# A two-layer graph kernel: written-out start, zeros for TensorE and GpSimd, reordered first copies, last weight tiles bank by bank

### What does this kernel compute?

```python
B, N, D = 8, 2048, 128
# layer 0
h = jnp.maximum(_layernorm(x, axis=-1), 0.0)
x1 = jnp.einsum('bnf,nw->bwf', h, adj)
x2 = 2.0 * jnp.einsum('bnf,nw->bwf', x1, adj) - h
hops = [h, x1, x2, x1, x2]          # both adjacency matrices are adj
x = x + jax.nn.relu(stack(hops) @ Theta1 + bias)
# layer 1
h = jnp.maximum(_layernorm(x, axis=-1), 0.0)
h = jnp.einsum('bnf,fo->bno', h, w)
e = leaky_relu((h @ a_src)[:, :, None] + (h @ a_dst)[:, None, :], 0.2)
e = jnp.where((adj > 0)[None], e, -jnp.inf)
x = x + jnp.einsum('bij,bjo->bio', softmax(e), h)
```

### What does the change do?

- The slots ahead of slot 1 are written out for each engine in an order of its own, instead of coming out of the common loops.
- VectorE makes the identity matrix (a ramp of 32 by five doublings, a transpose of a 32x32 block, a comparison, four copies). GpSimd no longer uses affine_select anywhere; the second block shares the first one's identity.
- TensorE multiplies zeros 14 times before the first transpose. GpSimd runs its comparison once on zeros.
- The copy of Theta goes out second (was fourth), the copies of the adjacency chunks are spread between those of x, and from then on a piece's x is asked for before the stores and masks of its slot.
- The high part of chunks 0 to 2 is made by GpSimd instead of ScalarE.
- The transpose of the second layer's W and the small product with it move from slots 29 and 30 to the start; their results get a PSUM bank of their own.
- In each slot, ScalarE's and VectorE's work for the current piece goes ahead of the split of the chunk three slots on, and the projection's waits for the free banks stand before the matmuls that need them.
- In the last batch entry, the last two weight tiles are multiplied bank by bank (all of bank 0 for both tiles, then bank 1, and so on) instead of tile by tile. The results are stored in four parts of 6, 6, 3 and 1 tiles of 128 rows instead of three, and the wait for these stores stands behind the second block's reading of the flag.

```diff
+FIRST = 3
+WARM = 14
...
+LAST_STORES = ((0, 2), (2, 4), (4, 5), (5, 6))
...
+        zeros = scaled[:, 0:W // D, :].rearrange("p t f -> p (t f)")
...
-            for j in range(4):
-                load_x(j)
-                if j == 2:
-                    sp.dma_start(th[:, :, :], theta.rearrange("(m f) o -> f m o", f=D)).then_inc(theta_in, DMA)
-                    sp.dma_start(bias_b[:, :], bias.partition_broadcast(P)).then_inc(theta_in, DMA)
-            for c in range(Q):
-                load_chunk(c)
+            load_x(0)
+            sp.dma_start(th[:, :, :], theta.rearrange("(m f) o -> f m o", f=D)).then_inc(theta_in, DMA)
+            load_x(1)
+            load_chunk(0)
+            sp.dma_start(bias_b[:, :], bias.partition_broadcast(P)).then_inc(bias_in, DMA)
+            load_x(2)
+            load_chunk(1)
             sp.dma_start(w_ext[:, 0:D], gw).then_inc(w_in, DMA)
             sp.dma_start(a_cols[:, 0:1], a_dst.rearrange("(f a) -> f a", a=1)).then_inc(w_in, DMA)
             sp.dma_start(a_cols[:, 1:2], a_src.rearrange("(f a) -> f a", a=1)).then_inc(w_in, DMA)
+            load_x(3)
+            load_chunk(2)
+            load_chunk(3)
...
+                for j in range(4, JOBS):
+                    if project_slot(j) == c - 1:
+                        load_x(j)
...
-            for k in range(0, NB, 2):
-                sp.wait_ge(part_out, min(NB, k + 2))
-                tiles = slice(k * PER, min(NT, (k + 2) * PER))
+            for first, end in LAST_STORES:
+                sp.wait_ge(part_out, end)
+                tiles = slice(first * PER, min(NT, end * PER))
                 sp.dma_start(out_v[B - 1][:, tiles], x1[1][:, tiles]).then_inc(part_stored, DMA)
-            sp.wait_ge(part_stored, -(-NB // 2) * DMA)
...
-            nc.gpsimd.memset(ident[:, :], 0.0).then_inc(ident_ready, 1)
-            pool.wait_ge(ident_ready, 1)
-            nc.gpsimd.affine_select(out=ident[:, :], in_=ident[:, :], compare_op=ALU.not_equal, fill=1.0,
-                                    base=0, pattern=[[-1, P]], channel_multiplier=1).then_inc(ident_ready, 1)
...
+            def first_high(c):
+
+                pool.wait_ge(a_in[c % RAW_RING], (c // RAW_RING + 1) * DMA)
+                nc.gpsimd.tensor_copy(a_hi[:, c % Q].rearrange("p k c -> p (k c)"),
+                                      a_raw[:, c % RAW_RING, :]).then_inc(first_hi, 1)
...
+            nc.gpsimd.memset(zeros, 0.0).then_inc(zeros_ready, 1)
+            pool.wait_ge(zeros_ready, 1)
+            nc.gpsimd.tensor_scalar(mask[:, 0, :], zeros, 0.0, None, ALU.is_gt).then_inc(zeros_ready, 1)
+
+            high_h(0)
+            pool.wait_ge(zeros_ready, 2)
+            first_high(0)
+            make_mask(0)
+            first_high(1)
+            high_h(1)
+            make_mask(1)
+            first_high(2)
+            make_mask(2)
+            high_h(2)
+            store_z(0)
+            for c in range(3, 6):
+                make_mask(c)
+            for s in range(1, LAST + NT):
...
+            deviation(0)
+            normalise(0)
+            deviation(1)
+            copy_ht(0, PS_T)
+            normalise(1)
+            deviation(2)
+            keep_z2(0)
+            copy_ht(1, PS_T)
+            high_part(0, 0)
+            stage_z1(0)
+            normalise(2)
+            deviation(3)
+            copy_ht(2, PS_T)
+            keep_z2(1)
+            stage_z1(1)
+            high_part(0, 1)
+            normalise(3)
+            deviation(4)
+            high(3)
+            normalise(4)
+            deviation(5)
+            for s in range(1, LAST + NT):
...
+            def sum_thetas():
+
+                dve.wait_ge(theta_in, DMA)
+                nc.vector.tensor_tensor(t_cat[:, 0, :], th[:, 2, :], th[:, 4, :], ALU.add).then_inc(set_up, 1)
...
-                    if last and k >= 2:
-                        add(k - 2)
+                    if last and k >= 1:
+                        add(k - 1)
                 if last:
-                    add(NB - 2)
...
+            nc.vector.memset(ident[:, :], 0.0).then_inc(ident_ready, 1)
+            nc.vector.memset(ramp[:, 0, 0:1], 0.0).then_inc(ramp_ready, 1)
+            for d in range(5):
+                dve.wait_ge(ramp_ready, d + 1)
+                nc.vector.tensor_scalar(ramp[:, 0, 1 << d:2 << d], ramp[:, 0, 0:1 << d], float(1 << d), None,
+                                        ALU.add).then_inc(ramp_ready, 1)
+            dve.wait_ge(ramp_ready, 6)
+            nc.vector.transpose(ramp[:, 1, :], ramp[:, 0, :]).then_inc(ramp_ready, 1)
+            dve.wait_ge(ramp_ready, 7)
+            nc.vector.tensor_scalar(ramp[:, 2, :], ramp[:, 0, :], ramp[:, 1, 0:1], None, ALU.is_equal).then_inc(ramp_ready, 1)
+            dve.wait_ge(ramp_ready, 8)
+            dve.wait_ge(ident_ready, 1)
+            for q in range(P // 32):
+                rows = slice(32 * q, 32 * (q + 1))
+                nc.vector.tensor_copy(ident[rows, rows], ramp[rows, 2, :]).then_inc(ident_ready, 1)
+
+            stats_a(0)
+            norms(0)
+            stats_a(1)
+            sum_thetas()
+            norms(1)
+            low_h(0)
+            stats_a(2)
+            low(0)
+            stage_z0(0)
+            norms(2)
+            dve.wait_ge(w_done, 1)
+            nc.vector.tensor_copy(w_t, ps[:, PS_W, 0:D]).then_inc(set_up, 1)
+            low_h(1)
+            low_part(0, 0)
+            dve.wait_ge(w_done, 2)
+            nc.vector.tensor_copy(w_ext[:, D:D + 2], ps[:, PS_W, 0:2]).then_inc(set_up, 1)
+            stats_a(3)
+            low(1)
+            stage_z0(1)
+            norms(3)
+            low_h(2)
+            low_part(0, 1)
+            stats_a(4)
+            low(2)
+            norms(4)
+            stats_a(5)
+            low(3)
+            stats_a(6)
+            for s in range(1, LAST + NT):
...
-                if s == 30:
-                    dve.wait_ge(w_done, 1)
-                    nc.vector.tensor_copy(w_t, ps[:, PS_T, 0:D]).then_inc(set_up, 1)
-                if s == 31:
-                    dve.wait_ge(w_done, 2)
-                    nc.vector.tensor_copy(w_ext[:, D:D + 2], ps[:, PS_Z2, 0:2]).then_inc(set_up, 1)
...
                 if j > 0:
-                    pe.wait_ge(z2_ready, j)
-                    pe.wait_ge(z1_staged, j)
                     pe.wait_ge(z0_staged, j)
+                else:
+                    pe.wait_ge(set_up, 4)
                 for b in range(HB):
                     nc.tensor.matmul(ps[:, PS_Z0, D * b:D * (b + 1)], ht[:, j % 2, D * b:D * (b + 1)], t_cat[:, 2, :],
                                      start=True, stop=True)
                 pe.wait_ge(ht_lo_ready, j + 1)
+                if j > 0:
+                    pe.wait_ge(z2_ready, j)
+                    pe.wait_ge(z1_staged, j)
+                else:
+                    pe.wait_ge(set_up, 7)
...
-            pe.wait_ge(ident_ready, 2)
-            for s in range(-3, LAST + NT):
-                if s == -2:
-                    pe.wait_ge(set_up, 7)
-                if 0 <= s < LAST:
+            pe.wait_ge(zeros_ready, 1)
+            for _ in range(WARM):
+                nc.tensor.matmul(ps[:, PS_W, 0:P], zeros[:, 0:P], zeros[:, 0:P], start=True, stop=True)
+            pe.wait_ge(ident_ready, 5)
+            transposes(0, PS_T)
+            project_a(0)
+            transposes(1, PS_T)
+            pe.wait_ge(w_in, 3 * DMA)
+            nc.tensor.transpose(ps[:, PS_W, 0:D], w_ext[:, 0:D], ident[:, :]).then_inc(w_done, 1)
+            project_a(1)
+            pe.wait_ge(set_up, 8)
+            nc.tensor.matmul(ps[:, PS_W, 0:2], w_t, a_cols, start=True, stop=True).then_inc(w_done, 1)
+            transposes(2, PS_T)
+            chunk(0)
+            project_a(2)
+            transposes(3, PS_T)
+            for s in range(1, LAST + NT):
+                if s < LAST:
...
-                if s == 29:
-                    pe.wait_ge(w_in, 3 * DMA)
-                    pe.wait_ge(ht_ready, JOBS)
-                    nc.tensor.transpose(ps[:, PS_T, 0:D], w_ext[:, 0:D], ident[:, :]).then_inc(w_done, 1)
-                if s == 30:
-                    pe.wait_ge(set_up, 8)
-                    pe.wait_ge(z2_ready, JOBS)
-                    pe.wait_ge(z1_staged, JOBS)
-                    nc.tensor.matmul(ps[:, PS_Z2, 0:2], w_t, a_cols, start=True, stop=True).then_inc(w_done, 1)
...
+            def bank_by_bank(b, e, slots):
+
+                for u in slots:
+                    pe.wait_ge(w_ready, b * NT + (NG - 1) * NW + (u + 1))
+                for t in range(NT):
+                    col = GC * (t % PER)
+                    for u in slots:
+                        last = nc.tensor.matmul(ps[:, t // PER, col:col + GC], wt[:, u, P * t:P * (t + 1)],
+                                                g[e][:, (NG - 1) * NW + u, 0:GC], start=False, stop=True,
+                                                skip_group_check=True)
+                        if t == NT - 1:
```

(121 more changed lines are left out.)

### Where does the old version spend its time?

How to read it: one execution, slowest core, us unless ns; L and a number is a source line. 1 busy time by engine, 2 the same in 40 slices (tenths; PEclk the granted TensorE clock), 3 DMA queues, 4 the chain that set the end, 5 groups by cost and what they waited for, 6 DMA issues and landing times. The chain is left out here.

```text
span 1235.7 us, 21727 instructions
## 1 busy us (share of the span) xinstructions
PE 1211.0 (98%) x7944; PEld 1096.6 (89%) x7944; DVE 932.4 (75%) x1540; ACT 465.6 (38%) x1031; POOL 400.4 (32%) x411
## 2 busy tenths in 40 slices
PE   5999999999999999999999999999999999999997
PEld 4899888888888888888888889999999999999997
DVE  6767788977666667967698979977777777777773
ACT  6878763332332352662356774330101010111201
POOL 4652257655455596334134444110000000000000
PEclk9999999999999999999999999999999999999999
DMA  8995568989998789859768998413213140404011
GB/s 207 249 241 194 205 221 291 311 265 177 298 306 280 222 204 227 281 163 257 185 194 306 308 327 294 132 53 107 85 53 105 32 136 0 136 0 136 0 35 34
DMA packets 216772, 224.26 MB, mean 181 GB/s; under 512 B 79793, under 2 KB 148305, under 8 KB 215665
## 3 DMA queue, kind: packets, MB, share of 16 engines
q1 hardware_dynamic: 204416, 182.04, 52.3%
q0 software_dynamic: 12272, 41.18, 8.8%
HBM read 147.39 MB, written 67.39 MB: 174 GB/s over the span
## 5 line engine op out<-in xcount | busy, mean ns | idle before, releaser
L1300 PE MATMUL ps<-g,wt 128*128 128x129 f32 (+1 forms) x4096 | 463.8, 276 | 0.0
L1300 PEld LDWEIGHTS ps<-g,wt 128*128 128x128 f32 x4096 | 461.2, 192 | 1.5 <-issue 0.2
L1281 PE MATMUL ps<-parts,a_hi 128*128 128x512 f32 x896 | 354.2, 395 | 0.7 <-DVE w_ext L1140 0.4
L1283 PE MATMUL ps<-parts,a_lo 128*128 128x512 f32 x896 | 349.2, 390 | 0.0
L1282 PE MATMUL ps<-parts,a_hi 128*128 128x512 f32 x896 | 349.0, 390 | 0.0
L880 DVE TENSOR_TENSOR a_lo<-a_raw,a_hi 128x512 fp32r<-128x512 f32 x224 | 191.8, 857 | 124.5 <-ACT a_hi L695 123.6
L695 ACT ACTIVATE a_hi<-a_raw 128x512 fp32r<-128x512 f32 x224 | 141.0, 630 | 284.9 <-PE ps L1283 278.4
L1283 PEld LDWEIGHTS ps<-parts,a_lo 128*128 128x128 f32 x896 | 168.2, 188 | 35.9
L1281 PEld LDWEIGHTS ps<-parts,a_hi 128*128 128x128 f32 x896 | 168.4, 188 | 34.1 <-DVE blocks L938 0.9
L1282 PEld LDWEIGHTS ps<-parts,a_hi 128*128 128x128 f32 x896 | 168.5, 188 | 31.8
L1035 DVE SCALAR_TENSOR_TENSOR wt<-a_raw,rq,mt 128x2048 f32<-128x2048 f32 x64 | 149.3, 2349 | 44.2 <-PE ps L1300 44.2
(11 more groups left out here) (103 smaller groups left out, 1022.8 us busy)
## 6 DMA issues: line engine op xcount, KB each, us to landing
a_raw<-in_adj SPq DMA_DIRECT2D x160, 256.0 KB, 4.1
xt<-in_x SPq DMA_DIRECT2D x64, 256.0 KB, 4.0
z_scratch<-z_st POOLq DMA_DIRECT2D x64, 256.0 KB, 3.6
zin<-z_scratch SPq DMA_DIRECT2D x64, 256.0 KB, 3.7
sum_scratch<-a_raw SPq DMA_DIRECT2D x64, 256.0 KB, 4.1
a_raw<-sum_scratch SPq DMA_DIRECT2D x64, 256.0 KB, 4.3
xt<-in_adj SPq DMA_DIRECT2D x48, 256.0 KB, 4.6
g<-g_scratch SPq DMA_DIRECT2D x8, 1040.0 KB, 7.6
```

What stands on the lines that cost most here:

```text
L1281: nc.tensor.matmul(acc(n, m), a_hi[:, q, mm, :], hi, start=k == 0, stop=False)
L1283: last = nc.tensor.matmul(acc(n, m), a_lo[:, q, mm, :], hi, start=False, stop=k == TILES - 1)
L1300: last = nc.tensor.matmul(ps[:, t // PER, col:col + GC], wt[:, u, P * t:P * (t + 1)], g[e][:, jj * NW + u, 0:GC], start=opens, stop=True, ...
```

### What were the times without the change?

| what | value |
|---|---|
| device time, median of 3 | 1237.22 us (1235.92 to 1238.5) |
| the profiled execution: device time / span | 1237.42 us / 1235.7 us |
| TensorE busy (matmuls) | 1211.0 us, 98% of the span |
| VectorE / ScalarE / GpSimd busy | 932.4 / 465.6 / 400.4 us |
| TensorE busy in the first 25 us | 0.00, 0.00, 1.93, 4.19, 4.48 us in each 5 us |
| TensorE busy from 30 to 60 us | 30.00 us |
| TensorE busy in the last 16 us | 8.03 us |
| mean granted TensorE clock | 0.998 |

### What happened to the run time?

About level: a run takes 0.14% more time than it did.

| | before | changed |
|---|---|---|
| device time, median of 22 executions each | 1237.79 us (1235.54 to 1239.51) | 1239.26 us (1236.78 to 1242.71) |
| ratio | | 1.0014 (95%: 1.0008 to 1.0021) |
| span of the profiled execution | 1235.7 us | 1237.6 us |

The changed kernel is 1.5 us slower; 1228.7 us was forecast. In the profile both stretches that the change was aimed at are shorter. Chunk 0 begins at 19.64 us (was 24.52), and from TensorE's last record to the end of the span there are 4.6 us (were 7.7). The profiled span is nonetheless 1.9 us longer (1237.6 against 1235.7), so about 10 us are lost in between.

The account below looks back on a forecast made before the run. TensorE was taken to bound the kernel, without a gap from about chunk 0 to the last weight tile. Front 5 us plus end 3.5 us made 8.5 us off 1237.2, so 1228.7 us; range 1224.5 to 1233.

Parts of the forecast that it names:

- 5 at the start: Before chunk 0: identity wait 1.9 us shorter, Theta sums 2.8 us, better order about another microsecond; 4.7, called 5 us.
- 3.5 at the end: Behind the last matmul: last add 1.5 us earlier, second block about 2 us sooner; 3.5 us in all.
- the term for the slots in the middle: From about chunk 0 to the last weight tile: TensorE has work without a gap, so nothing changes there.
- The strongest contrary case: First 30 slots: VectorE, ScalarE or copies fall behind, TensorE gaps 0.35 us each, about 10 us, giving 1239 us; held unlikely.
- The two waits of the forecast: Before chunk 0: TensorE stands 10.3 us for GpSimd's identity (1.9 us to gain) and 2.8 us for Theta's sums.
- the second block and the wait for the stores: After the stores: second block loses its identity and reads its flag while stores are under way; about 2 us.
- the earlier last add: Last two weight tiles bank by bank: bank 0 done about 1.7 us earlier, last add 1.5 us earlier.
- The zeros on TensorE: Warm-up multiplies before the first transpose: they lie in time that is idle anyway, given nothing of their own.

### Why was the prediction wrong?

The forecast was 8.5 us faster, 5 at the start and 3.5 at the end, with nothing lost in between; measured were 1.5 us slower (1239.26 against 1237.79 us, ratio 1.0014, 1.0008 to 1.0021).

1. **The main cause** is one line of the change that the forecast never looked at: in each slot ScalarE now copies a finished product out of PSUM behind its work for the current piece. Chunks 8 and 16 open banks that hold the first product, so TensorE stands 2.27 us at each until ScalarE gets there, and in the profiled execution its clock falls to the 1.2 GHz level after each, which costs another 1.7 us each: 8 us together. With these copies put back in front and all else left as changed, the kernel took 1232.22 us, 7.0 us less. The late copies alone, put into the old kernel, cost 3.9 us (1242.07 against 1238.19): there the gaps are 1.76 us each, and the clock stays up. Both directions show the same cause.

2. **The step that failed** is the term for the slots in the middle. It was put at nothing, and gaps in the first 30 slots were called unlikely, because in the old kernel "TensorE was full from 30 to 60 us". The runs showed 7.0 us lost there to the product copies. A full TensorE in the old kernel tells only that the old order kept up. A longer stretch wouldn't have told more, for at the places of the later gaps it was as full (5.00 of 5.00 us from 65 to 70 us, and again from 110 to 115). The sum also took the change as one of start and end. But the loops were reordered for every slot: the list of changes names only the split of the chunk, while the whole diff, of which an excerpt was shown, also moves `copy_product` behind the high part and behind two copies that wait for the end of the projection. The strongest contrary case named 1239 us, near what was measured, by another path (an engine or the copies falling behind by 0.35 us in every slot). The runs don't show that path: the loss is two gaps and what the clock does after them. That its number agrees is luck.

3. **The other reordered line.** VectorE's adds now stand behind its staging, which makes one gap of 1.47 us at chunk 24. With them in front as well the kernel took 1231.21 us; the gap is gone in the trace, the 1.0 us in the times is within their spread.

4. **The start, forecast at 5 us, gave about 3.3**: 1238.28 less 1231.21 us, less the 3.75 us of the end. This is a remainder, and all else that the change does stands in it too. The two waits of the forecast did go: the first transposes begin at 7.78 us (were 10.31), and none waits for the sums of Theta. What the sum left out was GpSimd. Its first comparison, on zeros, begins only at 9.5 us and ends at 11.2, and the high part of the first piece stands behind it though that piece is ready at 9.05 us; TensorE waits 2.67 us for this and for VectorE's split behind it. The Trainium skill, "GPSIMD Engine Reference", section "Instruction dispatch", says that the first call of freshly loaded code pays about 6 us with no instruction in the profile. Here the unexplained time is 8.14 us (8.90 before, ahead of the identity): idle time of that kind, but larger, and no run shows that loading is its cause. In the changed kernel's profile chunk 0 nevertheless began 4.9 us earlier (19.64 against 24.52), close to the forecast, partly by luck: TensorE's clock stayed up after the wait there. In the kernel with copies and adds in front it fell to the 1.2 GHz level, the matmuls of 256 columns took 0.41 us instead of 0.28, and chunk 0 began 3.4 us earlier than before. Part is given back at once: from 24 to 40 us the changed kernel's TensorE is idle for 1.55 us (0.30 before), waiting for copies of the piece and for its staging.

5. **The end, forecast at 3.5 us, gave 3.75** with the end alone put into the old kernel (1234.53 against 1238.28 us). The sum is right, its parts a little off: the second block and the wait for the stores gave 2.3 us in the profile (forecast: 2), the earlier last add 0.85 (forecast: 1.5). ScalarE's first division begins 3.0 us sooner (1222.51 against 1225.51 us), but the later ones then wait for TensorE to finish each bank.

6. **The zeros on TensorE, forecast at nothing, gave nothing** where it was measured, with product copies and adds in front: without them 0.9945 (0.9932 to 0.9959) of the old kernel, with them 0.9953 (0.9937 to 0.9970). In both profiles the matmuls behind the wait for GpSimd ran at the same pace, 0.41 us for 256 columns.

The profiled execution of the changed kernel closes to within 0.3 us: chunk 0 is 4.9 us earlier and the end 3.1 us shorter; against that stand 1.25 us more idle time of TensorE from 24 to 40 us, 4.5 us of gaps at chunks 8 and 16, 3.4 us of lower clock behind them, and 0.4 us more idle time from 150 to 200 us (the gap at chunk 24 less what was gained beside it). That is 1.6 us slower; the span is 1.9 us longer.

### What carries over to other kernels?

When a diff reorders a loop that all engines share, take each moved line and ask which bank or buffer it frees and who opens that next, in the slots where it acts and not in those that look full. Work that frees a PSUM bank for TensorE goes ahead of work that waits for TensorE's latest result. And count a gap of TensorE twice: for its length, and for what its clock may do after it, which the list of waits doesn't show.

### What did the runs show of the hardware?

- TensorE's clock fell to the 1.2 GHz level after gaps of 2.27 us (twice in the changed kernel's profile) and stayed up after gaps of 1.47 us and of 1.76 us (twice). It isn't certain for one length: with late product copies and a late high part in the old kernel there were two gaps of 2.27 us, and it fell after only one. At the start it fell after waits of 2.58 and 2.61 us in two kernels and stayed up after 2.67 us in the changed one; the pace of the matmuls agrees (0.41 us for 256 columns against 0.28).
- Among the changed kernel's 22 executions the three with a mean clock of 0.998 or 0.999 took 1236.78 to 1237.24 us, the five with 0.994 took 1240.15 to 1242.71. Much of its wider spread (5.9 us against 4.0 before) goes with the clock. The three are still 4.6 to 5.0 us above the 1232.22 us without late product copies, near the 4.5 us of the two gaps alone.
- The granted clock in the records isn't always what the matmuls show. In the first 22 us of the kernel before it reads 1.00, while four transposes took 1.12 us there and 0.60 at 27 us. Without the zeros it reads 1.00 from 14 to 16 us too, while matmuls of 256 columns took 0.41 us, as long as at a recorded 0.50 with the zeros.
- GpSimd's first computing instruction, affine_select or comparison, began at 8.9 to 10.3 us in every kernel of this study, after 7.8 to 8.9 us in which it waited for nothing that the profile shows; its memsets before that ran from 0.38 us on, the last at 0.86 us.
